# Attention probabilities divided in place on ScalarE and VectorE ahead of their turns, in place of reciprocals turned on TensorE

### Which function is being tuned?

```python
# layer 0, b: 2, g: 4 groups, h: 4 heads of a group, i and j: 1024, d: 128
s = jnp.einsum('bghid,bgjd->bghij', q * qk_mult, k * qk_mult)
s = s - INF_APPROX * (i < j)
p = jax.nn.softmax(s, axis=-1)
o = jnp.einsum('bghij,bgjd->bghid', p, v)
r = jnp.einsum('bghid,ghdm->bim', o, w_ao)
# layer 1, 16 heads, values of 128 made from rows of rank 64
scores = jnp.einsum('bqhd,bkhd->bhqk', q, k) * scale
probs = jax.nn.softmax(scores + mask, axis=-1)
out = jnp.einsum('bhqk,bkhd->bqhd', probs, v).reshape(bs, seq_len, H * DV)
return out @ wo
```

### What was edited?

In both layers, each strip of probabilities is multiplied in place by the reciprocal of its row sum before it is turned. Heads 0 and 2 of each row tile are done by ScalarE, heads 1 and 3 by VectorE, which also makes each head's reciprocal by itself. The first turn of a tile waits for all four. Step R makes nothing on TensorE or ScalarE any more; VectorE copies the product out of PSUM where it multiplied before.

```diff
+def with_quotients(steps, odd):
+    order, held = [], ("S", 0, HG - 1, 0)
+    for step in steps:
+        if held and (step[0] in "SN" and step[2] == 0 or step[0] in "TR" and (step[1] == held[1] and held[0] == "S")):
+            order += [("Q",) + held[1:]] if odd else []
+            held = None
+        order.append(step)
+        if step[0] in "SN":
+            if not odd and step[2] % 2:
+                order.append(("Q" if step[0] == "S" else "q", step[1], step[2] - 1, 0))
+            if odd and held:
+                order.append(("Q" if held[0] == "S" else "q",) + held[1:])
+            held = step
+    return order
-ACT_STEPS, DVE_STEPS = ([copies_first(steps, odd) for steps in STEPS] for odd in (0, 1))
+ACT_STEPS, DVE_STEPS = ([with_quotients(copies_first(steps, odd), odd) for steps in STEPS] for odd in (0, 1))
+QUOTIENTS = (True, True)
...
 # TensorE
+                        if kind == "R" and QUOTIENTS[L]:
+                            continue
...
                         elif kind == "T":
-                            if j == 0:
+                            if j == 0 and QUOTIENTS[L]:
+                                pe.wait_ge(s["pnA"], (n * TT + i) * 2 + 2)
+                                pe.wait_ge(s["pnV"], (n * TT + i) * 2 + 2)
...
 # ScalarE
+                def quotient(n, i, h):
+                    if QUOTIENTS[n // (B * G)]:
+                        act.wait_ge(s["rinv"], (n * TT + i) * 2 + h // 2 + 1)
+                        p = Pr[:, i % 2, h, 0:(i + 1) * P]
+                        af(p, p, ACT.Copy, scale=rinv[:, i % 2, h:h + 1]).then_inc(s["pnA"], 1)
...
-                        elif kind == "R":
+                        elif kind in "Qq":
+                            quotient(n + (kind == "q"), i, j)
+                        elif kind == "R" and not QUOTIENTS[L]:
...
 # VectorE
+                def quotient(n, i, h):
+                    v.wait_ge(s["exp"], n * NS + (HG * i + h + 3))
+                    if h % 2 == 0:
+                        ve.reciprocal(rinv[:, i % 2, h:h + 1], rsum[:, i % 2, h:h + 1]).then_inc(s["rinv"], 1)
+                    else:
+                        p = Pr[:, i % 2, h, 0:(i + 1) * P]
+                        link(ve.reciprocal(rinv[:, i % 2, h:h + 1], rsum[:, i % 2, h:h + 1]))
+                        ve.tensor_scalar(p, p, rinv[:, i % 2, h:h + 1], None, ALU.mult).then_inc(s["pnV"], 1)
...
+                        elif kind == "R" and QUOTIENTS[L]:
+                            v.wait_ge(s["av"], n * TT + (i + 1))
+                            w = HG * P if L == 0 else 2 * P
+                            ve.tensor_copy(OTs[:, 0:w], OTp[:, 0:w]).then_inc(s["ot"], 1)
```

More of the change, by code:

```diff
@@ L329, in program @@
         names = ["wos", "proj", "pc", "ropem", "qk", "scores", "nmax", "exp", "turn", "ptA", "ptV", "av", "rinv", "rt",
-                 "rs", "ot", "op", "xadd", "wq"]
+                 "rs", "ot", "op", "pnA", "pnV", "xadd", "wq"]
         s = {k: sem(k + "_attention") for k in names}
@@ L623, in group @@
                         elif kind == "T":
-                            if j == 0:
+                            if j == 0 and QUOTIENTS[L]:
+                                pe.wait_ge(s["pnA"], (n * TT + i) * 2 + 2)
+                                pe.wait_ge(s["pnV"], (n * TT + i) * 2 + 2)
+                            elif j == 0:
                                 pe.wait_ge(s["exp"], n * NS + (HG * i + HG + 2))
@@ L953, in attention @@
                     exponent(0, 0, h, h)
+                    if h % 2:
+                        quotient(0, 0, h - 1)
                 for n in range(NG):
@@ L1078, in maximum @@
                                             ALU.add, ALU.min, nmax[:, c % 2:c % 2 + 1]).then_inc(s["nmax"], 1)
+                def quotient(n, i, h):
+                    if not QUOTIENTS[n // (B * G)]:
+                        return
+                    v.wait_ge(s["exp"], n * NS + (HG * i + h + 3))
[5 more added lines that the diff above has]
+                        ve.tensor_scalar(p, p, rinv[:, i % 2, h:h + 1], None, ALU.mult).then_inc(s["pnV"], 1)
                 def row_statistics(n, t):
@@ L1176, in group @@
                         elif kind == "T":
-                            if j == 0:
+                            if j == 0 and not QUOTIENTS[L]:
                                 v.wait_ge(s["exp"], n * NS + (HG * i + HG + 2))
@@ L1219, in attention @@
                     maximum(0, 0, h)
+                    if h:
+                        quotient(0, 0, h - 1)
                 for n in range(NG):
```

### What does the profiler show before the change?

One profiled execution on the slowest core, in us unless ns is written; L12 is line 12 of the kernel. 1 busy time (PEld: TensorE's weight loads), 2 busy tenths in 40 slices (PEclk: granted clock), 3 DMA queues, 4 the chain that ended last, 5 costly groups with the idle time before them and its releaser, 6 DMA issues.

```text
span 2142.5 us, 27141 instructions
## 1 busy us (share of the span) xinstructions
PE 1981.7 (92%) x9498; PEld 1248.6 (58%) x9498; DVE 1036.6 (48%) x2595; ACT 924.4 (43%) x2180; POOL 958.5 (45%) x777
## 2 busy tenths in 40 slices
PE   7899999999999999999999898899999998689994
PEld 4555555555565555556555455555555555668883
DVE  4343335434343543434455655555555555844445
ACT  3443434344344444434455445445454544423331
POOL 1434344453524435363434344434544340667772
PEclk9999999999999999999999999999999998999997
DMA  6300001000000000000000000000000000358996
GB/s 236 118 1 1 23 0 28 0 23 1 22 1 1 23 1 23 1 1 20 4 1 1 0 1 1 1 1 1 1 1 1 1 15 19 108 150 234 241 236 163
DMA packets 51059, 91.21 MB, mean 43 GB/s; under 512 B 9968, under 2 KB 36592, under 8 KB 50416
## 3 DMA queue, kind: packets, MB, share of 16 engines
q1 hardware_dynamic: 38640, 72.72, 10.2%
q0 software_dynamic: 12288, 16.79, 4.3%
HBM read 72.32 MB, written 17.17 MB: 42 GB/s over the span
## 4 chain that ended last, share of the span: by engine, by line
PE 83%; DVE 10%; ACT 4%; issue 2%; DMA 1%; DVEq 0%; SPq 0%; ACTq 0%
PE sco L539 22%; PE ps L643 11%; PE ps L629 11%; PE ps L666 7%; PE ps L647 6%; PE ps L523 6%; PE sco L768 4%; PE ps L525 3%; PE sco L786 2%; PE ps L655 1%; PE ps L775 1%; PE ps L776 1%; DVE rtv L1077 1%; PE ps L562 1%; DVE Ss L1077 1%
## 5 line engine op out<-in xcount | busy, mean ns | idle before, releaser
L1384 POOL TENSOR_TENSOR rtv<-big,att 128x512 f32<-128x512 f32 (+1 forms) x135 | 171.4, 1270 | 814.0 <-ACT big L831 810.3
L629 PEld LDWEIGHTS ps<-ident,big 128*128 128x128 f32 x2304 | 274.1, 141 | 192.8 <-issue 143.8
L629 PE MATMUL ps<-ident,big 128*128 128x128 f32 x2304 | 327.4, 275 | 23.3 <-ACT big L825 7.2
L825 ACT ACTIVATE big<-rtv,nmax 128x128 f32<-128x128 f32 (+7 forms) x256 | 198.1, 774 | 304.4 <-DVE nmax L1077 304.1
L1187 DVE COPY PTs<-ps 128x512 f32<-128x512 f32 x216 | 148.7, 688 | 353.5 <-PE ps L629 353.1
L643 PE MATMUL ps<-PTs,vbig 128*128 128x512 f32 x576 | 296.2, 596 | 9.7 <-DVE PTs L1187 8.7
L539 PE MATMUL sco<-hT,big 128*128 128x512 f32 (+3 forms) x768 | 295.5, 503 | 0.4 <-DVE nmax L1077 0.2
L825 ACT ACTIVATE big<-Ss,nmax 128x128 f32<-128x128 f32 (+7 forms) x256 | 197.8, 773 | 139.2 <-DVE nmax L1077 138.3
L1077 DVE CUSTOM_DVE_ANT_0 rtv<-sco,rtv 128x128 f32<-128x128 f32 (+7 forms) x256 | 193.1, 754 | 122.3 <-PE sco L539 118.2
L1077 DVE CUSTOM_DVE_ANT_0 Ss<-sco,rtv 128x128 f32<-128x128 f32 (+7 forms) x256 | 192.1, 750 | 75.5 <-PE sco L539 62.5
L666 PE MATMUL ps<-att,OTs 128*128 128x256 f32 x768 | 189.2, 382 | 14.1 <-DVE OTs L1192 12.0
(11 more groups left out here) (231 smaller groups left out, 2755.0 us busy)
## 6 DMA issues: line engine op xcount, KB each, us to landing
att<-in_we SPq DMA_DIRECT2D x64, 496.0 KB, 4.0
att<-in_wq SPq DMA_DIRECT2D x8, 640.0 KB, 4.0
routed_sum<-rinvw SPq DMA_DIRECT2D x2, 2176.0 KB, 11.9
att<-in_wo SPq DMA_DIRECT2D x8, 512.0 KB, 4.9
vbig<-routed_sum SPq DMA_DIRECT2D x8, 512.0 KB, 8.0
att<-in_we SPq DMA_DIRECT2D x64, 48.0 KB, 4.5
X<-in_x SPq DMA_DIRECT2D x2, 1024.0 KB, 14.9
att<-in_rope SPq DMA_DIRECT2D x2, 1024.0 KB, 7.0
```

The source lines that it names most:

```text
L629: last_ = tr(ptp[c % 2][:, h * P:(h + 1) * P], Pr[:, i % 2, h, j * P:(j + 1) * P], ident[:])
L825: af(Pr[:, i % 2, j, 0:(i + 1) * P], Ss[c % 2][:, 0:(i + 1) * P], ACT.Exp, scale=-1.0, bias=nmax[:, c % 2:c % 2 + 1], accum_out=rsum[:, i ...
L1384: gp.tensor_tensor(r[lo:P, 0, :], q[lo:P], rope[lo:P, 0, w], ALU.mult).then_inc(s["ropem"], 1)
```

### How long did it take before?

| what | before |
|---|---|
| median of 3 runs | 2144.69 us |
| profiled execution | 2144.34 us |
| its span | 2142.5 us |
| TensorE (PE) busy | 1981.7 us, 92% |
| VectorE (DVE) busy | 1036.6 us, 48% |
| ScalarE (ACT) busy | 924.4 us, 43% |
| GpSimd (POOL) busy | 958.5 us, 45% |
| chain that ended last | PE 83%, DVE 10%, ACT 4%, issue 2% |
| exponentials (L825, 512 of them, all widths) | 774 and 773 ns mean |
| PE busy in 1400 to 1500 us | 97.43 us |

### What was expected?

The prediction took TensorE to bound attention. From 2145 us it took 60 for removed turned reciprocals and added 48 for divisions (38 at first turns, 10 for late copies and maxima), giving 2133 us, range 2095 to 2178.

### Faster or slower?

About level: a run takes 0.45% more time than it did.

The changed kernel takes 2156.76 us (median of 5 runs, 2152.66 to 2157.32) against 2144.69 us: ratio 1.0045, 95% interval 1.0034 to 1.0055. It is 12 us slower, where 12 us faster was predicted. The profiled execution took 2156.76 us, with a span of 2154.9 us.

A forecast was written before the change was run, and what follows sets the result against it.

The forecast's parts named there:

- What sets the time in attention: Attention: TensorE sets the time, busy for 97% of a stretch; added ScalarE and VectorE work costs by where it stands.
- What the removal gives: Turned reciprocals taken off TensorE in both layers: about 50 of 66 us busy and 12 us idle, 60 us off the path.
- What the divisions cost: First turns wait behind exponential, reciprocal and division, and copies and maxima stand behind divisions: 48 us added in all.
- Tiles 1 to 3 of each group, 38 us: First turns of 48 tiles without slack each wait 0.6 to 1.0 us for reciprocal and division, about 38 us.
- Wider tiles have more time, since two wider strips stand between: Wider tiles: two wider strips lie between exponential and turn, giving the division more time; no size given.
- 10 us for copies and maxima that stand late: Copies and maxima that stand behind a division: another 10 us put on.
- GpSimd lengthens VectorE's multiply: VectorE's division of 256 columns, 0.29 us alone, expected drawn out with GpSimd at work, like the copy's 0.62 us mean.
- The strongest way to slower: All 128 tiles lose 0.7 us as wide-tile divisions delay turns and maxima: 90 us, 2175 us; slower by over 0.2%: 0.34.

### Why was the prediction wrong?

The prediction was 2133 us, 12 us faster, from 2145 - 60 for the removed turns + 48 for the divisions' waits. The time was 2156.8 us, 12 us slower.

**What sets the time in attention: right.** TensorE was named as the bound. With heads 0 and 1 divided and with heads 2 and 3 divided, VectorE and ScalarE do the same work to within 5 us of busy time, and the kernels take 2090.2 and 2152.0 us. On these half-loaded engines the added work costs little; its place costs much.

**What the removal gives: right, a little low.** About 50 us of busy time and 12 us of idle were counted. With all divisions left out the kernel took 2077.7 us, 67.8 us less than before: 50.2 us of busy time and 17.1 us of idle in attention.

**What the divisions cost: the step that failed.** The term was 48 us; it measured 79.1 us (2156.8 - 2077.7). The main cause of the slower kernel is the chain from a tile's last exponential over the reciprocal and the divisions of heads 2 and 3 to the tile's first turn. With heads 2 and 3 alone divided the kernel took 74.3 us more than with none; with heads 0 and 1 alone, 12.5 us more. Head 3's, on VectorE, costs 64.2 us by itself, and head 2's, on ScalarE, 39.7 us; they overlap.

Attention in the changed kernel is 76.6 us longer than with no division: TensorE's idle time just ahead of first turns is 40.8 us more, its other idle time 15.3 us, and its busy time, for the same matmuls, 20.5 us. The prediction had 38, 10 and nothing for these. Of its parts:

- *Tiles 1 to 3 of each group, 38 us, from no slack between the last exponential and the turn.* The mechanism is right, the size too large. My sum over the trace of TensorE's idle just ahead of first turns, from the end of the matmul before, gives 6.2 us in layer 0 and 18.6 us in layer 1 for those tiles, 25 us in all and none before. A first turn of tile 1 waited 0.40 us in layer 0, where head 3's multiply took 0.35 us in all 8 groups (the prediction took 0.29 us for one without GpSimd beside it), and 1.19 to 1.27 us in layer 1, where GpSimd ran beside it and it took 1.14 to 1.23 us. Of the 16 first turns of tile 3, 12 did not wait. With head 3 alone divided and GpSimd's work cut, the wait of tile 1 is 0.40 us in both layers. So a wait of 0.6 to 1.0 us or more was met by some of the 48 tiles only.
- *Wider tiles have more time, since two wider strips stand between.* True of tiles 4 to 6, with 1.5 us of such idle over all groups. False of tile 7, the widest: behind it stand the next group's strips of 128 columns, the narrowest, while its last exponential and the division behind it are 1.15 and 1.13 us long. Its first turns waited 22.2 us in all, against 7.2 us before and 9.6 us with no division. The turn from one group to the next was left out of the sum, and that is 12.6 us.
- *10 us for copies and maxima that stand late.* Too small: idle away from first turns rose by 15.3 us. Dividing heads 0 and 1 alone, which makes no first turn wait, brought 9.6 us of it.
- *TensorE's longer busy time, and with it the granted clock, did not appear in the sum.* In attention, busy time for the same matmuls rose from 1596.35 us with no division to 1616.86 us. Over the whole span the mean granted clock is 0.982 with no division, 0.983 before the change and 0.974 after. By the trace's clock records TensorE stood at 1.2 in place of 2.4 GHz for 47.8 us of attention in the changed kernel and for 20.5 us both before and with no division, and it was busy in 40.3 and, with no division, 18.2 us of them. If work takes twice as long at half the clock, about 11 of the 20.5 us are clock, an estimate from these figures; the rest of the rise was not separated. Three of the ten stretches at the lower level begin just behind a wait of tile 7, of 2.18, 1.83 and 1.83 us. No run held the clock, so its share is not shown by an experiment.

**GpSimd lengthens VectorE's multiply: right, and a minor part.** In the changed kernel a multiply of 256 columns took 0.35 us alone and 1.22 us when it began 0.19 us into an instruction of GpSimd, and it ended 0.15 us behind that one's end. The Trainium skill says in "SBUF — State Buffer", section "Who interferes with whom", that tensor_scalar, the instruction of this multiply, can run in a mode that takes a pair of ports shared with GpSimd, that whichever of the two issues first holds the pair for its whole instruction, and that the other blocks. The trace agrees in the row just told. This did not decide the outcome: with GpSimd's work cut, head 3's division still cost 52.9 us, in place of 64.2 us.

**The strongest way to slower, of all 128 tiles losing 0.7 us each, is not what happened.** Its 90 us lie nearer to the measured 79.1 us than the 48 us do, but by luck: tiles 4 to 6 lost next to nothing at their first turns. The loss at first turns lies in the narrow tiles and in tile 7. The layers differ too: the change in layer 0 alone took 2142.3 us, a gain of about 3 us, and layer 1 adds 14.5 us. There TensorE has less to save (reciprocals busy for 27.2 us against 38.9 us), and its first turns wait longer (31.6 us against 18.8 us in my sum over the trace).

### What carries over to other kernels?

Work moved to engines that are half idle costs by its place: before adding a step between a producer and the bound engine's next use, find the slack of that edge (the time between the producer's end and that use) in the timeline, for every size of tile and for the turn from one group to the next, where a wide tile meets narrow neighbours. If the last item of a tile has no slack, weigh the wait of every tile against what the bound engine is spared: the same change gained about 3 us in layer 0 and lost 14.5 us in layer 1, where the waits were longer and less was spared. Items that finish early can take the work: dividing half of the heads, the early ones, cost 12.5 us, the late half 74.3 us. No kernel was tried that divides the early heads and scales the product of the late ones. Allow for TensorE's clock as well: with the new waits it stood at its lower level for 47.8 us of attention in place of 20.5 us.

### What did the runs show of the hardware?

- An in-place multiply of float32 by a per-row value on VectorE takes 0.75 us for 1024 columns and 0.35 us for 256 alone; ScalarE's takes 1.13 us for 1024. With head 3 alone divided and GpSimd at work, the mean of VectorE's for 768 columns was 1.26 us, against 0.62 us with GpSimd's work cut.
- Cutting GpSimd's work in attention took 15.7 us off a kernel with no division (2077.7 to 2062.0 us), though GpSimd was not among TensorE's waits. TensorE's waits for VectorE's copies of turned blocks ahead of layer 0's products fell from 11.3 to 8.1 us, and the granted clock was 0.985 against 0.982; what the rest is was not tried.
- The overlap with GpSimd is not chance: head 3's multiply in tile 1 took 1.14 to 1.23 us in all 8 groups of layer 1 and 0.35 us in all 8 of layer 0, and that of tile 4 (640 columns) met GpSimd in none, as the lists of both engines repeat with the groups.
- Two divisions that start behind the same exponential on two engines cost 64.2 and 39.7 us alone and 74.3 us together.
- TensorE's clock fell to its lower level for 3.4 us just behind single waits of 1.83 us, in attention where it is busy for over 90% of the time; others of its waits of 1.83 us were not followed by a fall.
